# A four-layer graph kernel: eight source buffers in its last round, another order of work in round 3, dense units spread anew

**Profile.** How to read it: one execution, slowest core, us unless ns; L and a number is a source line. 1 busy time by engine, 2 the same in 40 slices (tenths; PEclk the granted TensorE clock), 3 DMA queues, 4 the chain that set the end, 5 groups by cost and what they waited for, 6 DMA issues and landing times.

```text
span 2089.4 us, 27429 instructions
## 1 busy us (share of the span) xinstructions
PE 1222.2 (58%) x6275; PEld 1078.0 (52%) x6275; DVE 1559.8 (75%) x5391; ACT 1384.7 (66%) x4089; POOL 1418.2 (68%) x1391
## 2 busy tenths in 40 slices
PE   2445545454476676777776656666228665656562
PEld 2434545444354554667676645555127654545552
DVE  6878778777588888688887678888627867677674
ACT  1677887877666666578888688888725554545552
POOL 6777777776377777277774676665052777777776
PEclk9877777777555555566756555555566677777776
DMA  3556656564545545388877566665432323323221
GB/s 113 163 188 202 207 168 220 164 219 139 189 140 175 164 161 175 125 266 288 293 256 274 181 234 242 232 236 207 161 99 79 101 91 96 101 86 101 83 64 35
DMA packets 129307, 351.10 MB, mean 168 GB/s; under 512 B 32344, under 2 KB 36279, under 8 KB 129146
## 3 DMA queue, kind: packets, MB, share of 16 engines
q1 hardware_dynamic: 84970, 283.30, 37.8%
q0 software_dynamic: 44176, 66.06, 13.2%
HBM read 167.79 MB, written 182.91 MB: 168 GB/s over the span
## 4 chain that ended last, share of the span: by engine, by line
POOL 35%; ACT 17%; DVE 15%; issue 15%; PE 11%; DMA 6%; SPq 1%; DVEq 0%; POOLq 0%; ACTq 0%
POOL V L629 20%; POOL out_dram L664 10%; POOL XD L629 5%; DVE AG L1422 3%; PE bank L775 3%; PE bank L730 3%; ACT OT L1006 2%; PE bank L723 2%; ACT DY L979 2%; ACT space L1040 2%; ACT space L1132 2%; DVE din_st L1367 2%; DMA XD<-table 2%; ACT DXT L940 1%; ACT OT L1008 1%
## 5 line engine op out<-in xcount | busy, mean ns | idle before, releaser
L629 POOL DMA_INDIRECT V<-table,row_i x784 | 816.8, 1042 | 335.5 <-issue 251.4
L775 PE MATMUL bank<-w1x,DXT 97*128 97x96 f32 x1564 | 330.1, 383 | 160.2 <-ACT DSQ L953 113.0
L775 PEld LDWEIGHTS bank<-w1x,DXT 97*128 97x128 f32 x1564 | 313.0, 296 | 180.1 <-issue 146.6
L723 PE MATMUL bank<-ident,V 128*98 128x128 f32 (+1 forms) x392 | 92.3, 413 | 361.5 <-ACT plain_guess L1023 188.5
L922 ACT ACTIVATE XT<-bank 96x512 f32<-96x512 f32 (+1 forms) x246 | 143.6, 591 | 218.0 <-PE bank L723 217.0
L664 POOL DMA_INDIRECT out_dram<-OT,out_i x197 | 208.9, 1060 | 101.0 <-issue 59.4
L723 PEld LDWEIGHTS bank<-ident,V 128*98 128x98 f32 (+1 forms) x392 | 70.0, 193 | 375.5 <-ACT plain_guess L1023 196.4
L629 POOL DMA_INDIRECT V<-in_x,src_i x196 | 192.6, 983 | 64.8 <-issue 59.1
L629 POOL DMA_INDIRECT XD<-in_x,xd_i x197 | 192.5, 977 | 60.0 <-issue 59.7
L745 PE MATMUL bank<-ident,DX 128*96 128x128 f32 x782 | 189.4, 391 | 0.0
L1422 DVE SCALAR_TENSOR_TENSOR AG<-AG,keep_fwd,space 128x96 f32<-128x96 f32 (+1 forms) x392 | 144.9, 370 | 14.9
(11 more groups left out here) (243 smaller groups left out, 3218.7 us busy)
## 6 DMA issues: line engine op xcount, KB each, us to landing
DX<-in_x SPq DMA_DIRECT2D x39, 960.0 KB, 6.8
out_dram<-DY SPq DMA_DIRECT2D x39, 960.0 KB, 5.5
table<-space SPq DMA_DIRECT2D x96, 384.0 KB, 2.7
table<-OT SPq DMA_DIRECT2D x96, 384.0 KB, 4.5
XD<-table SPq DMA_DIRECT2D x96, 384.0 KB
sums<-AG SPq DMA_DIRECT2D x72, 384.0 KB
sums<-AG SPq DMA_DIRECT2D x24, 768.0 KB
V<-table,row_i POOLq DMA_INDIRECT x784
```

The source lines that it names most:

```text
L629: pool.indirect_dma_start(out=to[:, j, :], out_offset=None, in_=of, in_offset=bass.IndirectOffsetOnAxis(ap=indices[:, at + j:at + j + 1], ...
L723: last = pe.transpose(psT[k % 2][0:rows, j * P:(j + 1) * P], of[:, at + j, :], ident[:, :])
L775: last = pe.matmul(y_bank(k)[:, j * D:(j + 1) * D], DXT[d % 2][:, c * P:(c + 1) * P], w1x[0:D + 1, :], start=True, stop=True)
```

**Starting point.**

- median of 3 runs: 2085.68 us (2085.56 to 2086.7)
- profiled execution: 2091.19 us, span 2089.4 us
- busy: TensorE / VectorE / ScalarE / GpSimd: 58% / 75% / 66% / 68%
- indirect DMAs issued by GpSimd: 1177 for sources and destinations, 197 for the output
- round 4's gathers to the end of the span: about 1520 to 2089 us

**Computes.**

```python
edge_index = jnp.stack([src, dst])
x = _layernorm(x + _L0_gnn_ref(x, edge_index, W0, b0))      # mean over a node's edges of x[src] @ W + b
x = _layernorm(x + _L1_gnn_ref(x, src, dst, W1, b1))        # softmax-weighted sum of relu(x[src]), then (x + msg) @ W + b
x = _layernorm(x + _L2_gnn_ref(x, edge_index))              # two hops of h = segment_sum(norm * h[src], dst) with self loops
x = _layernorm(x + _L3_gnn_ref(x, edge_index, edge_attr, Wq, bq, Wk, bk, We, be, Wv, bv))
# last: score = exp(clip(sum_per_head(K[src] * Q[dst] / sqrt(12) * E), -5, 5)); sum(V[src] * score) / (sum(score) + 1e-6)
```

**Modification.**

- Round 4 has eight source buffers: the four old ones and four in the dense stream's input buffers (`DX`), which the fifth chunk may enter once the dense stream has read its last input. The scatter of chunk n-7 follows the gather of chunk n. The message buffers `M4` lie in the dense output buffers (`DY`) and wait for the dense stores.
- The gather of the last sums (`ends(4)`) comes before the last three chunks' scatters; before, it came before the last two's.
- Round 3: the result of the hop has three buffers for two; ScalarE scales the own rows one chunk ahead and does one dense tick ahead of the row's root and the others after it; VectorE does its ticks between the row sums and the refinement of the root.
- Ticks among round 2's chunks: 92 for 86; among round 3's: 77 for 83. Round 0 keeps one a chunk, at other places of TensorE's and ScalarE's programs.
- Squares of the dense stream: three buffers for two.

```diff
-    plan = [(0, [1] * (NCH - 1) + [0], 5), (1, [0] * NCH, 6), (2, spread(86, NCH - 2) + [0, 0], 6)]
+    plan = [(0, [1] * (NCH - 1) + [0], 5), (1, [0] * NCH, 6), (2, spread(92, NCH - 2) + [0, 0], 6)]
...
-        DSQ = [sb(f"DSQ{k}", [P, G, D]) for k in range(2)]
+
+        V4 = V + [t[:, k:k + C, :] for t in DX for k in (0, C)]
+        DSQ = [sb(f"DSQ{k}", [P, G, D]) for k in range(3)]
...
-        HOP, HOP3 = ([carve(C, D) for k in range(2)] for _ in range(2))
+        HOP, HOP3 = [carve(C, D) for k in range(2)], [carve(C, D) for k in range(3)]
...
-        M4 = [carve(C, W4) for k in range(2)]
+        M4 = [t[:, :, :].rearrange("p t d -> p (t d)")[:, 0:C * W4].rearrange("p (t d) -> p t d", d=W4) for t in DY[0:2]]
...
-        gv = Ring(sems("gv", 4), {r: real for r in ROUNDS})
+        gv = Ring(sems("gv", 4), {r: real for r in ROUNDS[:4]})
+        g4 = Ring(sems("g4", len(V4)), {4: real})
...
-                    if r == 4 and has(n - 4):
-                        pool.wait_ge(turned, turns.no[4, n - 4, "v", len(groups(real(n - 4))) - 1] + 1)
-                    gather(V[gv.slot(r, n)], row_i, first_col(r, n), real(n), table[r], gv, r, n)
-                    if r == 4 and n == 3:
-                        for k in range(3):
-                            pool.wait_ge(d_stored[k], 16 * len(range(k, ND, 3)))
-                    if r == 4 and has(n - 3):
-                        scatter(n - 3)
-                if r == 4:
-                    scatter(LAST - 2)
-                ends(r)
-            scatter(LAST - 1)
-            scatter(LAST)
+                    if r < 4:
+                        gather(V[gv.slot(r, n)], row_i, first_col(r, n), real(n), table[r], gv, r, n)
+                        continue
+                    ahead = len(V4)
+                    if n == 4:
+                        pool.wait_ge(d_turned, UNITS)
+                        pool.wait_ge(d_arg, ND)
+                    if has(n - ahead):
+                        pool.wait_ge(turned, turns.no[4, n - ahead, "v", len(groups(real(n - ahead))) - 1] + 1)
+                    gather(V4[g4.slot(4, n)], row_i, first_col(4, n), real(n), table[4], g4, 4, n)
+                    if n == ahead - 1:
+                        dense_stored(pool)
+                    if has(n - ahead + 1):
+                        scatter(n - ahead + 1)
+                if r < 4:
+                    ends(r)
+            for n in range(LAST - len(V4) + 2, LAST - 2):
+                scatter(n)
+            ends(4)
+            for n in range(LAST - 2, NCH):
+                scatter(n)
...
-                    if k > 1:
-                        act.wait_ge(d_red, k - 1)
-                    act.activation(DSQ[k % 2][:, 0:m, :], y, ACT.Square,
+                    if k > 2:
+                        act.wait_ge(d_red, k - 2)
+                    act.activation(DSQ[k % 3][:, 0:m, :], y, ACT.Square,
...
-            for n in range(NCH + 2):
+            def own_first(n):
                 if has(n):
                     landed(act, xe, 3, n)
                     after(act, hop, 3, n - 2)
...
+
+            own_first(0)
+            for n in range(NCH + 2):
+                ticks = list(TICK[3, n]) if has(n) else []
                 normalise(3, n - 2)
                 if has(n - 1):
                     w = wide_of(n - 1)
                     after(act, hop, 3, n - 1)
                     after(act, arg, 3, n - 2)
-                    me.send(act.activation(SQ3[:, 0:w, :], HOP3[1 - n % 2][:, 0:w, :], ACT.Square), squared, 3, n - 1)
+                    me.send(act.activation(SQ3[:, 0:w, :], HOP3[(n - 1) % 3][:, 0:w, :], ACT.Square), squared, 3, n - 1)
+                own_first(n + 1)
+                dense(ticks[:1])
                 row_root(3, n - 1)
-                dense(TICK[3, n] if has(n) else ())
+                dense(ticks[1:])
...
             def exponent(n):
                 if has(n):
                     after(act, score, 4, n)
+                    if n == 0:
+                        dense_stored(act)
                     after(act, run, 4, n - 2)
...
             for n in range(NCH + 1):
+                ticks = list(TICK[3, n]) if has(n) else []
                 if has(n):
...
                     after(dve, scaled, 3, n)
-                    after(dve, upd, 3, n - 2)
-                    me.send(dve.tensor_tensor(HOP3[b][:, 0:w, :], HOP[b][:, 0:w, :], MO[b][:, 0:w, :], ALU.add), hop, 3, n)
+                    after(dve, upd, 3, n - 3)
+                    me.send(dve.tensor_tensor(HOP3[n % 3][:, 0:w, :], HOP[b][:, 0:w, :], MO[b][:, 0:w, :], ALU.add), hop, 3, n)
                 if has(n - 1):
                     w, at = wide_of(n - 1), first_col(3, n - 1)
                     row_sums(3, n - 1, SQ3, edeg1[:, at:at + w])
+                dense(ticks)
+                if has(n - 1):
                     after(dve, root, 3, n - 1)
                     after(dve, upd, 3, n - 2)
                     me.send(refine_of(row_s, 0, w), norm, 3, n - 1)
-                if has(n):
-                    dense(TICK[3, n])
             dense(TICK[3, "end"])
```

More of the change, by code:

```diff
@@ L239, in build @@
         DY = [sb(f"DY{k}", [P, DC, D]) for k in range(3)]
-        DSQ = [sb(f"DSQ{k}", [P, G, D]) for k in range(2)]
+        V4 = V + [t[:, k:k + C, :] for t in DX for k in (0, C)]
+        DSQ = [sb(f"DSQ{k}", [P, G, D]) for k in range(3)]
         DXT = [sb(f"DXT{k}", [D + 1, DC * P]) for k in range(2)]
         stdt = [sb(f"stdt{k}", [DC, P]) for k in range(2)]
-        space = sb("space", [P, 11072])
+        space = sb("space", [P, 10520])
         place = [0]
@@ L390, in landed, with dense_stored @@
                 eng.wait_ge(ring.sem(r, n), ring.value(r, n))
+        def dense_stored(eng):
+            for k in range(3):
+                eng.wait_ge(d_stored[k], 16 * len(range(k, ND, 3)))
         def by_rows(psum, m):
@@ L567, in _ @@
                     sources(n + 1)
+                store_rows(0, n - 2)
                 store_plain24(n - 2)
-                store_rows(0, n - 2)
                 store_plain1(n)
@@ L827, in _ @@
             for n in range(NCH):
-                ticks = list(TICK[0, n])
-                for i in ticks:
+                first, second = TICK[0, n][:1], TICK[0, n][1:]
+                for i in first:
                     dense_std(i)
@@ L832, in _ @@
                 look_up(n, 1)
+                for i in first:
+                    dense_times(i)
                 after(pe, x1_root, 0, n)
                 turn(VX[gv.slot(0, n)], 0, n, "x", D + 2)
-                for i in ticks:
+                for i in first:
                     dense_turn(i)
@@ L838, in _ @@
                 messages(n)
+                for i in second:
+                    dense_turn(i)
                 look_up(n, 3)
-                for i in ticks:
+                for i in second:
+                    dense_std(i)
                     dense_times(i)
@@ L880, in _ @@
                 parts = groups(real(n))
-                landed(pe, gv, 4, n)
-                turn(V[gv.slot(4, n)], 4, n, "v")
+                landed(pe, g4, 4, n)
+                turn(V4[g4.slot(4, n)], 4, n, "v")
                 landed(pe, xe, 4, n)
@@ L1004, in normalise @@
                         if r in (1, 3):
-                            row = psX[b][j // G][:, j % G * D:(j % G + 1) * D] if r == 1 else HOP3[b][:, j, :]
+                            row = psX[b][j // G][:, j % G * D:(j % G + 1) * D] if r == 1 else HOP3[n % 3][:, j, :]
                             last = act.activation(to, row, ACT.Copy, scale=scale)
@@ L1052, in _ @@
                 ticks = list(TICK[0, n]) if has(n) else []
-                for i in ticks:
+                first, second = ticks[:1], ticks[1:]
+                for i in first:
                     dense_products(i)
+                    dense_stds(i)
                 normalise(0, n - 2)
@@ L1058, in _ @@
                     plain_roots(n)
-                    for i in ticks:
-                        dense_stds(i)
+                    for i in first:
                         dense_turned(i)
                     evacuate(0, n, "x", real(n), D + 2)
+                    for i in second:
+                        dense_products(i)
                     plain_rows1(n)
                     evacuate_yz(n)
+                    for i in second:
+                        dense_turned(i)
                     after(act, arg, 0, n - 1)
@@ L1071, in _ @@
                     dense_roots(i)
+                for i in second:
+                    dense_stds(i)
+                for i in ticks:
                     dense_scaled(i)
@@ L1376, in dense_sums @@
                     dve.wait_ge(d_sq, k + 1)
-                    me.send(dve.tensor_reduce(d_sum[d % 2][:, at:at + m], DSQ[k % 2][:, 0:m, :], AX, ALU.add), d_red)
+                    me.send(dve.tensor_reduce(d_sum[d % 2][:, at:at + m], DSQ[k % 3][:, 0:m, :], AX, ALU.add), d_red)
                 d = d_begin(i, TIMES_AT + DU + 1)
```

**Estimate beforehand.** The prediction took GpSimd to set round 4's pace and a ring between ScalarE and VectorE to bound round 3. It summed 2085.7 - 38 - 20 = 2028 us, with 2006 to 2052 us in 8 of 10 cases.

**After the run.** Change in run time: +3.5%.

| | before | after |
|---|---|---|
| median | 2086.19 us (2085.56 to 2089.52) | 2158.44 us (2157.14 to 2162.0) |
| ratio | | 1.0346 [1.0328, 1.0364] |
| span of the profiled execution | 2089.4 us | 2155.4 us |

The kernel became 3.5% slower: 72 us by the medians, 66.0 us by the two traces (the traced execution of the kernel before took 2091.19 us, 5 us over its median). The table splits both traces at the rounds: a round begins with GpSimd's first gather in it, round 4 with the scatter of the row that the seam hands on (`table<-OT,head_row`).

The account below looks back on a forecast made before the run.

Parts of the forecast that it names:

- 38 us gained at the start of round 4: Round 4's start: with eight buffers 32 more gathers, 40 us of work, fit before the first scatter; -38 us.
- 20 us in round 3: Round 3: a dense unit and a third hop buffer fill waits of ScalarE and VectorE; -20 us.
- nothing in rounds 0 and 2: Round 0 has the same units and stays with GpSimd; round 2 pays what round 3 gains from six units; no change.
- a ring between ScalarE and VectorE alone: Round 3: ScalarE and VectorE, 85% and 82% busy, wait for each other; the new order gives -20 us.
- the stop of 40.3 us: Round 4: GpSimd's only large stop, before the first scatter, on rows ScalarE normalises; should vanish almost whole, -38 us.
- the same work: Round 4's end: seven chunks of scatters are left instead of three, claimed to be no extra work.
- the two waits: Round 3: ScalarE waited 27.5 us for the sums' arguments, VectorE 18.8 us for rows that free the hop buffer.
- ScalarE's idle 42 us: Round 3: the most ScalarE could give; about half of it was forecast as gain, -20 us.
- net zero: Six dense units move from round 3 to round 2, whose engines are as full; one gains what the other pays.
- The way to slower: Round 4's gathers delay loads by 40 us, round 2 pays up to 18, round 3 gives half: 2095 us; slower 0.04.
- the 34 instructions of GpSimd's pace in 45 us: Round 4, 1545 to 1590 us: GpSimd issued only 13 of the 34 gathers and scatters its pace allows.

**Why the prediction was wrong.**

The forecast was 2028 us, with 38 us gained at the start of round 4, 20 us in round 3, and nothing in rounds 0 and 2. The kernel took 2158.4 us.

**The main cause.** ScalarE scales round 3's own rows one chunk ahead, but SyncE asks for the rows that this needs only behind its waits for the sums of the chunk at hand and for the normalised rows. Such a load takes 5 us in the changed kernel's trace. Before, it had some 9 us to land in (one was issued at 1306.36 us and its rows used at 1315.76). Now it came to stand inside every chunk's loop: load, own rows, dense units and roots on ScalarE, root's refinement and sums on VectorE, SyncE's wait, next load. From one such load to the next it was 18.9 us in the mean (20.2 us in a turn followed link by link), 14.3 before. ScalarE's waits for that load went from 7.7 to 151.5 us, and round 3 from 362.7 to 454.7 us. With the load asked for earlier in SyncE's program, ahead of both waits and one chunk further ahead, and nothing else touched, the kernel took 2019.0 us; with the own rows scaled at their old place, 2016.2 us; with that one move made in the kernel before, 2196.7 us for 2086.3. This is shown from both sides. The Trainium skill's page "DMA: Bandwidth & Descriptors", section "Anatomy of one DMA — SWDGE (gpsimd) path", says that DMA engines don't wait on semaphores, and that a wait is served by the issuing sequencer before it dispatches. The trace of the changed kernel agrees for SyncE's queue: the load goes out at 1319.83 and 1340.01 us, each time behind the store that waits for the sums, though the DMA engines were busy only 0.55 of the stretch from 1180 to 1460 us.

**The step that failed.** The forecast treated round 3 as a ring between ScalarE and VectorE alone, and took the new order for something that could only fill their waits. It never asked who supplies the rows that ScalarE now wanted a turn sooner. Two things that stand in the code would have shown it: the load's place in SyncE's program, behind the wait for the same chunk's sums, and that the change moved its reader ahead and left the load where it was.

**Round 4: right, slightly too large.** The forecast was that 32 more gathers fill the stop of 40.3 us before the first scatter. They did: the first scatter of the changed kernel was issued at 1701.3 us, 82.4 us after the round's start, with no wait but the 0.3 us of issue; before, it was 81.3 us, half of them idle. The round fell by 32.8 us for 38 forecast. GpSimd's waits explain 29 us of it: 41.6 us of waits for ScalarE's rows went, and 10.0 us of such waits and 2.7 us for the last sums came, near the end, where the forecast counted nothing ("the same work"). Another 6 us is GpSimd's own busy time, 401.8 us before and 395.7 after for the same 395 instructions; why it fell was not tried. Against it, 2.6 us more lie behind the last scatter. With rounds 2 and 3 as before, and so with little but this left, the kernel took 2052.8 us, 33.5 us less than before.

**Round 3 without the ring: right in kind, too small.** The forecast gave 20 us for filling the two waits, ScalarE's for the sums' arguments and VectorE's for a hop buffer. With the own rows at their old place round 3 took 316.1 us; with its old order as well, two hop buffers and six ticks more, 356.2. ScalarE's wait fell from 40.7 to 10.5 us, VectorE's of 19.9 us went. ScalarE was busy 282.3 us of the first and 296.2 us of the second, idle 33.8 and 60.0 us. So of these 40 us some 14 are the six ticks that went to round 2, and 26 are left for the order and the buffer; against round 3 of the kernel before (busy 295.8 us, idle 66.9) they are 33 (estimates, from one trace each). The forecast's bound, ScalarE's idle 42 us, was read from 280 us of the round's 362.7.

**Round 2: net zero was forecast for the six ticks.** Round 2 took 281.4 us with 86 ticks and 293.3 with 92 in the two traces just named, 286.2 and 293.2 us in those of the kernel before and the changed one: 7 to 12 us for six ticks. By ScalarE's busy time round 3 got some 14 us back. No run moved the ticks alone. By medians rounds 2 and 3 together gained 36.6 us where the ring was absent, for 20 forecast.

**The way to slower was the wrong one.** The forecast priced it at 2095 us by gathers that hold back round 4's first loads. Those loads came no later: ScalarE waited 30.1 us for them in the traces of before and after alike. Its price also comes to 2094 us by its own terms (2085.7 + 18 - 10), and the 34 instructions of GpSimd's pace in 45 us are 33 at 1.36 us each; neither slip touches the forecast.

What the parts add up to, by medians: eight buffers and the small changes -33.5 us, round 3's order, buffer and moved ticks -36.6, own rows a chunk ahead without the load +142.2 (2158.4 - 2016.2). Together +72.1 us of 2086.3. Each part is the step from one kernel to the next, so the sum can't come out otherwise and is no check; each step stands on its two medians.

**What to carry to other kernels.**

When an engine's work is moved a turn ahead, move the load that feeds it as well, and look what stands before that load in the program that issues it: a wait for the present turn's result closes a ring through the DMA's latency. Where the busy shares of all engines fall together, as here ScalarE's from 85% to 64% and VectorE's from 82% to 64%, and one of them waits for a short load, suspect such a ring; follow the chain for one turn and see which link does no work on any engine. A gather that GpSimd can issue ahead is worth the stop it fills when GpSimd is what the round's length hangs on.

**What the runs showed that had not been expected.**

- A load of 384 KB that takes 5 us cost about 142 us over 25 chunks, 5.7 us a chunk, though no engine was over 65% busy in the stretch of the round that was read. A chunk of round 3 took 18.2 us in the mean (454.7 / 25), 14.5 us before, and 12.6 us (316.1 / 25) with the own rows at their old place.
- The issue of one load on SyncE's queue, 0.456 us in the median, took up to 17.8 us in the kernel before, and up to 17.9 us in the changed kernel; in both the long ones lie in round 4. They aren't free. In the kernel before, the chain that ended with the first scatter at 1601.5 us, and so the stop of 40.3 us, runs through two of them, an issue of 7.93 us and then this load, of whose 32.16 us to landing the issue takes 17.82:

```profile
1525.76 7.93 SPq L540
...
1534.87 32.16 DMA XD<-table
```

  The further gathers fill that stop and don't shorten the chain. What holds such an issue, and what a shorter one would give, was not tried.
